# Small output pieces issued from GpSimd, and PSUM banks of the inverse cleared by ScalarE instead of TensorE

**Profile.** The page is one execution under the profiler, slowest core; times in us unless marked ns, Lnnn a source line. Parts: engine busy times, 40 slices in busy tenths (PEclk is TensorE's granted clock), DMA queues, the critical chain, the costliest instruction groups (busy, mean ns, idle before and its releaser), DMA issues.

```text
span 178.5 us, 6392 instructions; the slowest of 8 cores (177.3 to 178.5 us)
## 1 busy us (share of the span) xinstructions
PE 166.6 (93%) x2734; PEld 146.8 (82%) x2734; DVE 94.6 (53%) x331; ACT 74.0 (41%) x206; POOL 48.3 (27%) x97
## 2 busy tenths in 40 slices
PE   4699899999999998998999999999989999999992
PEld 2489889988978777678999978879788999999982
DVE  0025346893994986855666636885542643333321
ACT  2000358437264583543333444661474444333320
POOL 8016233142342150515666507101400000000000
PEclk9999999999999999999999999999999999999999
DMA  5899997999600000000000038993000000000000
GB/s 86 201 293 269 342 233 157 290 283 350 221 2 0 4 0 2 6 4 4 0 0 0 0 78 278 290 297 126 0 4 0 2 6 0 4 0 4 0 4 26
DMA packets 8028, 17.23 MB, mean 97 GB/s; under 512 B 1724, under 2 KB 4296, under 8 KB 8008
## 3 DMA queue, kind: packets, MB, share of 16 engines
q1 hardware_dynamic: 7892, 16.89, 33.1%
q10 hardware_dynamic: 116, 0.06, 0.1%
HBM read 16.83 MB, written 0.11 MB: 95 GB/s over the span
## 4 chain that ended last, share of the span: by engine, by line
PE 44%; DVE 4%; ACT 2%; issue 1%; POOL 1%; POOLq 0%; DVEq 0%
PE ps L659 11%; PE ps L828 11%; PE ps L812 10%; PE ps L677 2%; PE ps L489 1%; PE ps L792 1%; PE ps L733 1%; PE ps L732 1%; PE ps L689 1%; PE ps L690 1%; ACT L1002 1%; PE ps L765 1%; PE ps L493 1%; DVE stat_sb L1128 1%; DVE qm_sb L1165 1%
## 5 line engine op out<-in xcount | busy, mean ns | idle before, releaser
L998 ACT ACTIVATE ht_sb<-ps,b1t_sb 128x148 f32<-128x148 f32 x48 | 15.8, 380 | 20.2 <-PE ps L812 17.2
L1236 DVE TENSOR_TENSOR ht_sb<-ht_sb,cb_sb 128x148 f32<-128x148 f32 x48 | 13.4, 312 | 20.0 <-ACT ht_sb L998 19.5
L812 PE MATMUL ps<-xm_sb,w1t_sb 64*128 64x148 f32 x288 | 20.7, 292 | 0.5 <-ACT ht_sb L998 0.5
L812 PEld LDWEIGHTS ps<-xm_sb,w1t_sb 64*128 64x128 f32 x288 | 18.7, 187 | 2.0 <-issue 1.4
L828 PE MATMUL ps<-ht_sb,w2t_sb 128*64 128x148 f32 x288 | 19.9, 291 | 0.0
L828 PEld LDWEIGHTS ps<-ht_sb,w2t_sb 128*64 128x64 f32 x288 | 17.9, 137 | 0.9 <-issue 0.9
L1303 POOL TENSOR_TENSOR v_sb<-x_sb,cst_sb 128x228 f32<-128x228 f32 x24 | 14.3, 625 | 12.2 <-PE ps L659 12.2
L1267 POOL TENSOR_TENSOR ex_sb<-ex_sb,rz_sb 114x304 f32<-114x304 f32 (+1 forms) x18 | 11.5, 638 | 22.1 <-DVE rz_sb L1062 22.1
L521 PE MATMUL ps<-wtok_sb,pt_oth_sb 128*126 128x192 f32 x96 | 17.1, 328 | 0.0
L521 PEld LDWEIGHTS ps<-wtok_sb,pt_oth_sb 128*126 128x126 f32 x96 | 15.6, 188 | 1.0 <-issue 0.9
L566 PEld LDWEIGHTS ps<-kt_sb,qm_sb 128*114 128x114 f32 x128 | 14.0, 180 | 2.0 <-issue 1.5
(11 more groups left out here) (165 smaller groups left out, 269.4 us busy)
## 6 DMA issues: line engine op xcount, KB each, us to landing
w1t_sb<-w SPq DMA_DIRECT2D x8, 576.0 KB, 11.6
w2t_sb<-w SPq DMA_DIRECT2D x8, 576.0 KB, 6.8
pt_oth_sb<-pat_oth SPq DMA_DIRECT2D x8, 378.0 KB, 9.7
wqk_sb<-wqk SPq DMA_DIRECT2D x4, 192.0 KB, 8.6
wtok_sb<-w_tok SPq DMA_DIRECT2D x3, 192.0 KB, 4.1
pickt_sb<-pick SPq DMA_DIRECT2D x1, 512.0 KB
wv_sb<-wv SPq DMA_DIRECT2D x4, 72.0 KB
wproj_sb<-wproj SPq DMA_DIRECT2D x1, 288.0 KB
```

Of the source, the lines that this page charges most:

```text
L812: last = mm(h_bank[hidden_bank(j + i)][:, 0:MC], w1t[rows, e, f // 2, c, :], xm[rows, c, :], start=(c == 0), stop=(c == KC - 1))
L998: nc.scalar.activation(ht[:, j % RING, :], h_bank[hidden_bank(j)][:, 0:MC], ACT.Gelu, bias=b1t[:, e, f:f + 1])\
L1236: VE.tensor_tensor(ht[:, j % RING, :], ht[:, j % RING, :], cb[:, j // FC, :], ALU.mult).then_inc(hc_done, 1)
```

**Old kernel.**

- device time, median of 3: 180.57 us (179.92 to 180.67)
- the profiled execution's own time: 180.33 us
- its span, first to last instruction, slowest core: 178.5 us (cores 177.3 to 178.5)
- busy TensorE, VectorE, ScalarE, GpSimd: 93%, 53%, 41%, 27%
- granted TensorE clock, all 40 slices: 9 tenths or more
- packets of the queues q1 / q10: 7892 / 116

**Computes.**

```python
h = tok(x, W, b, emb_table)                       # 32 x 37 x 192
# Nystroem attention on layernorm(h), 12 heads, 64 landmarks (27 of them padding)
attn2 = softmax(q_landmarks @ k_landmarks.T)
z = attn2.T / (max(col_sums) * max(row_sums))     # maxima over ALL images and heads
for _ in range(6):
    xz = attn2 @ z
    z = 0.25 * z @ (13*I - xz @ (15*I - xz @ (7*I - xz)))
h = h + (attn1 @ (z @ (attn3 @ v))) @ w_proj.T + b_proj
h = h + ffn_block(layernorm(h))                   # attention, router, top 2 of 8 experts (192 -> 768 -> 192)
return h
```

**Modification.** It does three things. The 5-row pieces of all four images go out from GpSimd's queue, with a semaphore of their own; SyncE and ScalarE issue the 32-row pieces alone. The banks of the inverse are cleared by ScalarE copies of zeros (steps Z) instead of TensorE's products (steps C), and TensorE waits for them before the first writer of such a bank. The orders of the steps change: TensorE has M5 before B14, V0 in the place of clears, B15 and B16 before A0; ScalarE has Z0 to Z2 ahead of X12, Z3 behind Q4, A0 and A1 later. TensorE's empty instructions at the start go from 109 to 125.

```diff
-PE_LEAD = 109
+PE_LEAD = 125
...
-                    "Q3 M3 E9 S5 T8 S6 T9 M4 Q4 C0 B14 C1 C2 A0 B15 B16 B17 A1 M5 V0 V1 G0 G1 M6 G2 M7 M8 G3").split()
+                    "Q3 M3 E9 S5 T8 S6 T9 M4 Q4 M5 B14 V0 B15 B16 A0 B17 A1 M6 V1 G0 G1 G2 M7 M8 G3").split()
...
-        ACT_ORDER = ("T0 T1 Q0 T2 T3 X0 X1 Q1 T4 X2 X3 T5 X4 X5 Q2 T6 X6 X7 T7 X8 X9 Q3 T8 X10 X11 T9 X12 X13 Q4 X14 A0 "
-                     "X15 A1 X16 X17 V0 G0 G1 G2 G3").split()
+        ACT_ORDER = ("T0 T1 Q0 T2 T3 X0 X1 Q1 T4 X2 X3 T5 X4 X5 Q2 T6 X6 X7 T7 X8 X9 Q3 T8 X10 X11 T9 Z0 Z1 Z2 X12 X13 Q4 Z3 X14 "
+                     "X15 A0 X16 X17 A1 V0 G0 G1 G2 G3").split()
...
                 sp.wait_ge(outs_done, t + 1)
-                for rows in OUT_ROWS:
+                for rows in OUT_ROWS[0:1]:
                     sp.dma_start(out[t * PER, rows, :], outs[rows, t, :]).then_inc(out_done, 16)
-            sp.wait_ge(out_done, 16 * OWN * len(OUT_ROWS))
+            sp.wait_ge(out_done, 16 * OWN)
...
-            def clear(b):
-
-                mm(b[:, 0:NP * S], idle[:, 0:128], idle[:, 0:NP * S], start=True, stop=True)
...
                 pe.wait_ge(an_done, 2)
+                if pair == 0:
+                    pe.wait_ge(cleared, OWN - 1)
...
             for s in range(PER):
                 own_u(s)
-            clear_inverse(OWN - 1)
+            pe.wait_ge(cleared, OWN)
...
+            def clear(s):
+
+                if s < 2:
+                    act.wait_ge(h_done, TILES)
+                else:
+                    act.wait_ge(*((xt_sb, TILES) if s == 2 else (qk_sb, QK_PIECES * len(CHUNKS))))
+                copy(inv_bank[s][:, 0:NP * S], idle[:, 0:NP * S]).then_inc(cleared, 1)
...
                 act.wait_ge(outs_done, t + 1)
-                for rows in OUT_ROWS:
+                for rows in OUT_ROWS[0:1]:
                     nc.scalar.dma_start(out[t * PER + 1, rows, :], outs[S + rows.start:S + rows.stop, t, :]).then_inc(out_done, 16)
...
             run_sequence(inverse, chain)
+            for t in range(OT):
+                pool.wait_ge(outs_done, t + 1)
+                for i in range(PER):
+                    for rows in OUT_ROWS[1:]:
+                        G.dma_start(out[t * PER + i, rows, :], outs[i * S + rows.start:i * S + rows.stop, t, :]).then_inc(rest_done, 16)
+            pool.wait_ge(rest_done, 16 * OWN)
```

**Estimate beforehand.** Bounds: the serial softmax of the last four batches around the change, then issue and landing of eight output pieces. Middle -0.4 us, end 0 to +0.6 us, so about no change: 180.4 us, range 179.1 to 182.2.

**Outcome.** Run time went up by 1.5%.

The changed kernel takes 183.21 us (median; 182.36 to 185.0) against 180.62 us: the ratio is 1.0151 with a 95% interval of 1.0115 to 1.0187, or 2.7 us slower by that ratio. The forecast was no change at 180.4 us.

What follows compares the result with a forecast made beforehand.

Steps and rivals of the forecast that it cites:

- Middle: -0.4 us: From the last scores to the inverses' start: clears leave TensorE and steps are reordered, 0.4 us faster in sum.
- the shorter path: Middle: batch 15 starts near 66.5 us instead of 67.31, when ScalarE's keys and queries are ready; inverses start 0.3 us earlier.
- the clear behind the last products: Before the first square: this 0.65 us clear ends just as the square can start; removing it was given 0.1 us.
- The term for batch 17: Middle: 66.5 + 1.62 + 0.98 = 69.1 to 69.2 us against 69.50, so batch 17 starts 0.3 us earlier.
- the end: Output issue: two issues per hardware queue save up to 0.9 us, but GpSimd's four in series leave 0 to +0.6 us.
- the guess of 0.6 us: Kernel's end: at 0.6 us for each GpSimd issue, its queue ends at 177.7 us, costing +0.6 us.
- The strongest slower way: Kernel's end: GpSimd takes 1 us per piece, ends at 179.3 us, +2.2 us, kernel 182.3 us; slower had chance 0.32.
- ScalarE's four copies: Middle: four copies of about 0.36 us, three in some 1.3 us of waits before the last chunk's copies: no cost.

**Why the prediction was wrong.**

**The main cause: TensorE's clock fell to half on some cores.** The new order moves the column sums of batches 10 and 11 and the values of the first pair of images ahead, out of the stretch between the last transposes and the last column sums. TensorE then waits 1.0 us there for GpSimd's last division. Behind this wait, on about four cores in ten (40 of 96 over 12 executions, counted by a mean granted clock under 0.982), the granted clock drops from 1.00 to 0.50, from 2.4 to 1.2 GHz, for 6.8 us on the two cores of the profiled execution, right into the loop of the inverse, which TensorE bounds. Such a core takes 1.9 us longer (180.62 against 178.70 us on average), and since the slowest of eight cores sets the time, nearly every execution pays: in 10 of the 12 the slowest core was one of these.

Two products of zeros in that wait brought the kernel from 1.0151 to 1.0025 times the kernel before, with no such core in 80, although a later wait of 0.5 us before the first square stayed. The reverse holds too: the new order alone, with the clears still on TensorE and the outputs as before, took 184.37 us against 180.34, with 30 such cores in 32; 0.7 us of that are a longer path to the first square, which the cores that kept their clock show too. And with the clears moved to ScalarE in the old order, which has no such wait, no core of the profiled execution fell there.

The Trainium skill, page "TensorE: Matmul & The Clock Gate", section "What's actually happening", says that "the default state is throttled, and activity releases the throttle"; by that rule, the trace agrees in that the twelve falls traced in this stretch, in three kernels, all begin 0.2 to 2.4 us behind the wait, and in that filling the wait ended them. It does not settle which cores fall, since others had the same wait of 1.0 us and stayed at 1.00.

**The step that failed: "Middle: -0.4 us".** This was the gain expected in the stretch from the last scores to the start of the inverse. The prediction opened with TensorE being busy 4.4 to 5.0 us of every 5 and counted each microsecond taken from it as free or won. It never asked what the new lists leave TensorE to do while the serial softmax runs out. The sum let the clock stay at 1.00 without a reason. The wait could have been read from the trace before: between the last transposes and the last sums TensorE had just enough steps to stay busy (2.00 us of every 2 from 72 to 80 us), and the change takes two of them, some 1.2 us, out. The middle alone, with the outputs issued as before, measured +1.4 us (181.89 against 180.34; ratio 1.0079, 1.0045 to 1.0113) instead of -0.4.

**Right in mechanism, a little small: the shorter path.** The prediction had batch 15 start when ScalarE's copies of keys and queries are done, and the inverses 0.4 us earlier in all: 0.3 by batch 17, 0.1 by the clear behind the last products. Batch 15 did start 0.05 us behind the copies instead of 0.85. Counted from the start of these copies, batch 17 begins at 3.71 us instead of 4.24, and the first square at 13.45 instead of 13.97, on every core that kept its clock: 0.5 us, all of it by batch 17 and none by the last clear. The term for batch 17 was too small: it added the whole lengths 1.62 + 0.98 us of the batches and transposes ahead of it, which overlap and take 1.55 + 0.91 from start to start, and it rounded 69.50 less 69.1 down to 0.3. It measured 0.5. With the clock held by the two products of zeros and the outputs issued as before, the kernel measured 179.85 us against 180.81, a gain of 1.0 us (0.65 to 1.3); this path accounts for half of it, and the rest was not found.

**Overlooked: the new order gave back part of what the clears won.** With the clears moved to ScalarE but the old order kept, batch 15 starts just as early, the first transposes of the own images run while TensorE waits for ScalarE's copies anyway, and batch 17 waits only for VectorE. The first square then comes 13.14 us behind the start of the copies: 0.8 us gained instead of 0.5. Moved ahead of batch 17, the transposes stand in the path and cost 0.3 us.

**Right in kind, off in size: the end.** The prediction said that GpSimd's issues replace the saving, 0 to +0.6 us. With this part alone the kernel took 181.57 against 180.34 us, +1.1 us. The issue itself was near the guess of 0.6 us (0.76 us for the first, 0.52 for each other). Two terms were left out: GpSimd starts 0.28 us after the other two queues, and from the end of its last issue to the end of the span it takes 1.8 us where it was 1.4 before. The Trainium skill, page "DMA: Bandwidth & Descriptors", section "SWDGE vs HWDGE vs iDMA", has GpSimd's cores compute the descriptors in software and calls the hardware's setup faster; the traces agree, with 0.58 us on average for one issue from GpSimd (2.31 for four) against 0.36 to 0.45 from the other two.

**The strongest slower way was the wrong one.** The strongest way to a slower kernel was named as GpSimd needing 1 us an issue, for 182.3 us. The measured 183.21 lies beyond it and beyond the range, because the cause with the larger price was not among the rivals.

**Right: ScalarE's four copies cost nothing that shows.** Its last copies of queries start 1.68 us behind the start of the last products of that stage, with the clears there and without (65.45 - 63.77 and 65.26 - 63.58). With the clears alone moved to ScalarE, in the old order, the kernel measured 1.0018 times the kernel before (0.9984 to 1.0052), and no core of the profiled execution was at half speed from 70 to 90 us.

**What to carry to other kernels.**

When a change takes work from TensorE or moves it ahead, ask what TensorE does while the serial chain of the other engines runs out: here steps off the critical path had kept it busy and its clock at 1.00. Price what follows at either clock. Read the granted clock core by core, since a fall that hits four cores in ten hits nearly every execution of an eight-core kernel. Where such a wait must stay, products of zeros into a free bank can fill it (here two of them gained 1.3%). Change the owner of a step and the order of steps apart: here the moved clears shortened the path by 0.8 us, and the new order took 0.3 us and the clock back. And the last few small transfers were cheaper in pairs behind those of SyncE and ScalarE (3.2 us from the first issue to the end) than four in series from GpSimd (4.4 us).

**What the runs showed that was not expected.**

A wait of 1.0 us was followed by a fall of the clock, but not on every core: with the same steps core 0 stayed at 1.00 and core 7 fell to 0.50 there, in one execution. With the order alone it fell in 30 of 32 cases, with the whole middle in 34 of 64, though the wait is 1.0 us in both; this was not settled.

The kernel before has such a fall elsewhere. Core 2 of its profiled execution spends 3.4 us at 0.50 around 129 us, among the first products of the experts:

```profile
core 2: us, PE busy (x) PEld busy (x) DVE busy (x) ACT busy (x) POOL busy (x), PEclk, DMA share, GB/s
128.00:130.00 2.00, 2.00 (x20) 2.00 (x17) 1.64 (x12) 1.48 (x2) 0.00 (x0) 0.50 0.00 0
```

From the first square to the end this core takes 99.9 us and the others 98.8 to 99.3, and its mean clock is 0.990. A mean clock alone does not tell which fall a core had.

In the loop of the inverse some cores show one more wait of TensorE that no other engine ends, at different lengths. With the clears alone on ScalarE, five of the eight cores have it at 1.05 to 1.33 us (the longest before is 0.45, on core 4). Core 1:

```profile
79.74 0.49 PE L648 MATMUL ps<-w_sb,v_sb 64*38 64x38 f32 x18
81.56 1.64 PE L648 MATMUL ps<-w_sb,v_sb 64*38 64x38 f32 x77 [1.33 <-issue]
```

In the profiled execution this takes back what the earlier first square had won. Cores 0 and 4, without this wait, take 98.6 to 98.7 us from the first square to the end; cores 3, 5 and 6, with 1.05 us of it, take 99.8 to 99.9. What causes the wait was not tested.
